# Two chained cross-attention layers: five warm-up matmuls at the start instead of thirteen

### What is the reference?

```python
# layer 0: the last 298 context rows are "image" tokens, the first 77 are text
q = x @ Wq; text, ip = ctx[:, :77], ctx[:, 77:]
text_out = softmax(q_h @ (text @ Wk)_h.T / 4) @ (text @ Wv)_h
text_probs = softmax(q @ (text @ Wk).T / 4)              # over all channels
sem = (text_probs @ text) @ ip.T / 4
ip_probs = softmax(q_h @ (ip @ Wk_ip)_h.T / 4 + 0.5 * sem) * spatial_mask
x = (text_out + ip_probs @ (ip @ Wv_ip)_h) @ Wout + bout + x
# layer 1: the last 8 context rows are image tokens, 4 of them dummies; the mask comes from boxes
q = x @ w_q; text, ip = ctx[:, :-8], ctx[:, -8:]
out = softmax(q_h @ (text @ w_k)_h.T / 4) @ (text @ w_v)_h
out += softmax(q_h @ (ip @ w_k_ip)_h.T / 4 + mask) @ (ip @ w_v_ip)_h
return out @ w_out + b_out + x
```

### What was edited?

The count of the warm-up matmuls goes from 13 to 5. Nothing else changes: not their operands, nor the waits before and after them, nor the list of steps.

```diff
@@ -327,7 +327,7 @@
                    pv[0][:, :], pv[1][:, :]]
         ZEROED = len(cleared) + 1
         MASK_STEPS = 8
-        WARM = 13
+        WARM = 5
 
         LATE = 5
 
```

### Where does the old version spend its time?

The page is one execution under the profiler, slowest core; times in us unless marked ns, Lnnn a source line. Parts: engine busy times, 40 slices in busy tenths (PEclk is TensorE's granted clock), DMA queues, the critical chain, the costliest instruction groups (busy, mean ns, idle before and its releaser), DMA issues.

```text
span 287.4 us, 7259 instructions; the slowest of 8 cores (285.2 to 287.4 us)
## 1 busy us (share of the span) xinstructions
PE 277.8 (97%) x2850; PEld 243.1 (85%) x2850; DVE 185.4 (65%) x572; ACT 135.6 (47%) x306; POOL 54.2 (19%) x105
## 2 busy tenths in 40 slices
PE   7999999999999999999999999999999999899997
PEld 4799997669999889889999889889888988787875
DVE  3648688651459798644397879553689885027733
ACT  2456416744322666833323776643131385345650
POOL 1804910000283000000490000002470001040000
DMA  6995846697464204834472415115481002651001
GB/s 156 293 314 127 197 55 182 168 254 164 109 153 126 64 4 105 198 83 99 107 179 48 150 35 119 43 44 117 102 204 42 4 24 41 145 130 36 2 5 40
DMA packets 21764, 32.10 MB, mean 112 GB/s; under 512 B 5564, under 2 KB 17306, under 8 KB 21723
## 3 DMA queue, kind: packets, MB, share of 16 engines
q1 hardware_dynamic: 17154, 22.66, 30.7%
q0 software_dynamic: 3552, 7.83, 12.3%
q10 hardware_dynamic: 1024, 1.15, 1.4%
HBM read 11.93 MB, written 0.57 MB: 44 GB/s over the span
## 4 chain that ended last, share of the span: by engine, by line
PE 71%; DMA 15%; ACT 6%; DVE 5%; issue 2%; SPq 1%; POOL 0%; ACTq 0%; DVEq 0%
PE ring_banks L1001 38%; PE outputs_pair L1154 9%; PE ring_banks L1131 8%; PE ring_banks L1115 8%; PE ring_banks L1011 4%; DMA prob<-in_w_v_ip_dram 4%; DMA w_whole<-in_w_v_ip_dram 3%; DMA prob<-in_w_k_text_dram 3%; ACT prob L603 2%; DMA q_st<-max_rows 2%; DMA out_dram<-x_mid 2%; PE outputs_pair L1115 2%; PE ring_banks L1262 2%; DVE row_max L792 2%; DMA k_st<-k_lo 1%
## 5 line engine op out<-in xcount | busy, mean ns | idle before, releaser
L1001 PE MATMUL ring_banks<-w_hi,ctx_hi 128*125 128x320 f32 (+1 forms) x128 | 41.7, 325 | 0.5 <-ACT val L523 0.2
L1131 PE MATMUL ring_banks<-q_st,k_st 103*125 103x224 f32 x240 | 39.9, 285 | 0.5 <-DMA q_st<-max_rows 0.2
L809 DVE TENSOR_TENSOR prob<-ring_banks,semT 125x448 f32<-125x448 f32 x60 | 34.4, 619 | 8.8 <-PE ring_banks L1131 8.0
L1001 PE MATMUL ring_banks<-w_hi,ctx_lo 128*125 128x320 f32 (+1 forms) x128 | 39.6, 309 | 0.0
L1001 PE MATMUL ring_banks<-w_lo,ctx_hi 128*125 128x320 f32 (+1 forms) x128 | 39.6, 309 | 0.0
L1154 PE MATMUL outputs_pair<-prob,val 125*17 125x112 f32 x1280 | 37.4, 260 | 1.0 <-ACT prob L603 0.6
L603 ACT ACTIVATE prob<-prob 125x448 f32<-125x448 f32 x60 | 32.8, 577 | 11.8 <-DVE prob L809 11.4
L1115 PE MATMUL ring_banks<-k_st,q_st 96*112 96x376 f32 (+1 forms) x130 | 36.8, 354 | 1.5 <-ACT max_rows L523 0.4
L1131 PEld LDWEIGHTS ring_banks<-q_st,k_st 103*125 103x125 f32 x240 | 33.3, 188 | 4.8 <-issue 2.9
L797 DVE CUSTOM_DVE_ANT_0 ring_banks<-ring_banks,sem_f 112x298 f32<-112x298 f32 x80 | 37.3, 466 | 0.0
L1154 PEld LDWEIGHTS outputs_pair<-prob,val 125*17 125x17 f32 x1280 | 28.6, 97 | 7.4 <-ACT prob L603 3.0
(11 more groups left out here) (141 smaller groups left out, 485.4 us busy)
## 6 DMA issues: line engine op xcount, KB each, us to landing
ctx_in<-in_ctxT_dram SPq DMA_DIRECT2D x4, 752.0 KB, 6.3
k_st<-k_hi POOLq DMA_DIRECT2D x16, 141.0 KB, 2.8
k_st<-k_hi SPq DMA_DIRECT2D x16, 141.0 KB, 3.0
q_st<-q_hi SPq DMA_DIRECT2D x24, 84.0 KB, 2.2
k_st<-k_hi POOLq DMA_DIRECT2D x16, 94.0 KB, 2.4
k_st<-k_hi SPq DMA_DIRECT2D x16, 94.0 KB, 2.2
q_st<-q_hi SPq DMA_DIRECT2D x24, 56.0 KB, 2.3
wq<-in_Wq_dram SPq DMA_DIRECT2D x2, 576.0 KB, 12.2
```

The lines of the kernel that those rows point to most:

```text
L809: nc.vector.tensor_tensor(prob[0:CT, n % 2, c * GROUP_W:(c + 1) * GROUP_W].rearrange("p (h s) -> p h s", h=4), bank(b, "exp", 0, g, c)[0:C ...
L1001: last = nc.tensor.matmul(dst, *terms[t], start=(t == 0), stop=(t == n - 1))
L1131: last = nc.tensor.matmul(t[0:CT, r * PAIR_W:r * PAIR_W + PAIR_W], k_st[place][0:K_EXP, p, c * CT:c * CT + CT], q_st[place][0:K_EXP, p, :] ...
```

### What were the times without the change?

| what | value |
|---|---|
| time, median of 3 runs | 290.72 us (289.93 to 291.55) |
| profiled execution's own time | 289.22 us |
| its span on the slowest core (core 1) | 287.4 us (cores: 285.2 to 287.4) |
| PE busy | 277.8 us, 97% |
| PE weight loads busy | 243.1 us, 85% |
| DVE, ACT, POOL busy | 65%, 47%, 19% |
| chain that ended last | PE 71%, DMA 15%, ACT 6%, DVE 5% |
| mean granted TensorE clock, each core | 1.00 |

### What happened to the run time?

The kernel now needs 1.2% more time.

| what | before | after |
|---|---|---|
| time, median of 4 runs each | 290.38 us (289.93 to 291.55) | 294.39 us (291.91 to 295.42) |
| ratio | | 1.0122 (95% interval 1.0083 to 1.0161) |
| profiled execution's own time | 289.22 us | 295.13 us |
| spans of the 8 cores | 285.2 to 287.4 us | 286.2 to 293.3 us |
| mean granted TensorE clock | 1.000 on all | 0.982 to 0.994 |

The page after, slowest core (core 4): header, TensorE's busy share, and its share and granted clock in 40 slices.

The account below looks back on a forecast made before the run. The prediction took TensorE to bound the kernel. It added 2.5 us for the half-speed clock at the start: 290.7 + 2.5 = 293.2 us, range 291.0 to 294.4.

Parts of the forecast that it names:

- start term: First real products after the warm-ups: half-speed clock loses 1.5 to 2.9 us, taken as 2.5 us on the slowest core.
- the warm-up is off the path: Kernel start: on core 1 the first product still waits 0.61 us after the warm-up passes before its weights load.
- fewer of them free nothing: Kernel start: eight fewer warm-ups gain no time, as the first product waits for loaded and split weights.
- the clock would be low when the real products begin: After about 5 us of TensorE idle: half speed for 3 to 6 us, losing 1.5 to 2.9 us.
- the full engine passes this loss on to the end, but for 0.4 us: Behind the start: TensorE has next to no gaps, so at most about 0.4 us of the loss may vanish.

### Why was the prediction right in direction, right in size by luck, and missed most of the cause?

**The forecast was 293.2 us (291.0 to 294.4), slower; measured were 294.39 us, at the upper edge of the range, 1.22% slower.** The main cause was not in the forecast: eight warm-ups fewer are 32 TensorE instructions fewer, and that moved a fetch of TensorE's instructions into a data transfer that TensorE waits for. This is worth 3.2 to 3.6 us. The start as a whole was worth about 0.4 us, where the forecast had 2.5. A start term that was too large stood in for a cause that was missing, so the number is luck: by the start alone the time would have been about 290.4 + 0.4 = 290.8 us, just below the range.

**That the warm-up is off the path and that fewer of them free nothing held on four of the eight cores only.** The forecast read it from the slowest core, core 1. There, and on cores 2, 4 and 7, the first product's weights began to load 0.23 us after VectorE had ended the split of the first weight into high and low part, before as after the change. On cores 0, 3, 5 and 6 of the kernel before, that load began 0.50 to 1.65 us after the end of the split, and only with the last warm-up pass, so the warm-ups held the first product up by 0.3 to 1.4 us. From core 3's timeline, before (line 714 is the split):

```profile
7.17 4.22 PEld L1199 LDWEIGHTS ring_banks<-rowT 128*112 128x112 f32 x15 [0.25 <-issue]
9.01 0.82 DVE L714 TENSOR_TENSOR w_lo<-prob,w_hi 128x640 fp32r<-128x640 f32 x1 [0.25 <-ACT w_hi L532]
11.49 0.15 PEld L1001 LDWEIGHTS ring_banks<-w_hi,ctx_hi 128*78 128x78 f32 x1
```

In the profiled execution with five warm-ups it is 0.23 us on all eight, and on those four cores the first product came 0.5 to 1.3 us earlier. So the change also gave something back, which the forecast had put at nothing.

**That the clock would be low when the real products begin, and cost 1.5 to 2.9 us, held for the stretch itself.** On all eight cores the granted clock was 0.50 (1.2 GHz) when the products began or within 0.2 us of it, after 3.6 to 5.8 us of idle, and it was back at 1.00 (2.4 GHz) 2.7 to 5.7 us after the first product. The stretch from the first product to the first query product grew from 7.1 to 9.1 us, by 2.0 us. By the Trainium skill ("TensorE: Matmul & The Clock Gate", "What's actually happening") the low clock is the default and activity lifts it; this trace agrees, as the clock was low behind the idle stretch and rose while the products ran, which started 0.27 us apart at the low level and 0.15 us at the high one.

**That the full engine passes this loss on to the end, but for 0.4 us, was the step that was mis-sized: 2.5 us were forecast.** By 193 us the median core was 1.4 us behind, not 2.0: the first product had come 0.2 us earlier, and some 0.4 us came back in the stretch behind the start. In the time of the kernel, which is that of the slowest core, it was worth less still. With five warm-ups, the half-clock start, and 32 idle instructions behind the warm-ups, the kernel took 290.10 us against 289.48: a ratio of 1.0013 (0.9985 to 1.0040), 0.4 us, and 1.2 us at most. The median span of a core over these executions was 287.0 us against 286.2. How much of the start's 2.0 us the earlier first product paid for, and how much was absorbed later, was not isolated.

**The largest term was missing: when TensorE's instructions are fetched.** TensorE's instructions come in blocks of 16 KB by a DMA, 23 in the run, and with 32 instructions fewer the 16th of these fetches moved from 196 to 199 us to 206 to 210 us. There it met a 56 KB transfer of stacked queries that TensorE waits for. Where the fetch began within 1.72 us of the transfer's issue, one of the transfer's 16 packets started only as the instruction packet ended, and the transfer took 3.0 to 3.8 us to land instead of 1.9. TensorE stood idle for 1.35 to 2.1 us on four of the eight cores, and on three of them the granted clock then fell to 0.50 once more. On the slowest core the 33.7 us stretch around it (from about 193 to 227 us) became 37.1 us, 3.4 us more: about 1.9 us of it the wait, the rest the half clock. One such core among eight sets the time of the kernel.

**Both directions were measured.** With five warm-ups and the 32 instructions put back as idle waits, the loss went from 1.22% to 0.13%. With the clock kept at full speed by eight wide warm-ups, but as few instructions as in the changed kernel, the kernel was 1.14% slower, the stall on seven cores; the same kernel with 32 idle instructions more had a ratio of 0.9991 (0.9958 to 1.0023), and no stall. So the instruction count is worth 1.1 to 1.2%, 3.2 to 3.6 us. With five warm-ups and the count as changed, but the queries' transfer issued 4 us earlier, the ratio was 1.0055: this one collision is worth some 1.9 us of it.

**What stays open.** The last kernel still lost 1.6 us, 1.2 us more than the one with the count put back. Whether that is the other fetches, which stood elsewhere in it too, or noise (1.0031 to 1.0079 against 0.9985 to 1.0040) was not resolved. Nor was why the block's fetch moved by as much as it did: the instruction at which TensorE stood when it came lies 87 to 99 records further on in the trace after, core against core, beside the 32 that are missing. And on two cores the sixteenth packet had been due at about 1.3 us, before the recorded start of the fetch at 1.52 and 1.72 us; what held it until then no run shows. Lastly, in two of 27 executions of the kernel before (292.4 and 292.7 us) one core was some 4 us longer than usual, at a mean clock of 0.988; no trace of them was kept, so whether such a collision happens there at times is not known.

### What carries over to other kernels?

When a change alters how many instructions an engine executes, every later fetch of its instructions falls at another place of the program, and where an engine has no slack one of them may land on a transfer that it waits for. Before a loss or a gain of about 1% is put down to what the edit meant to do, compare the landing times of the awaited transfers and the places of the instruction packets in both traces, and time the kernel once with the count put back by instructions that do nothing. A transfer that lands just in time (here, in the kernel before, within about 0.1 us of its reader being free) is the one to issue earlier. And whether a step is off the path is to be read on all cores, not on the slowest alone.

### What did the runs show of the hardware that was not expected?

- A fetch of one 16 KB block of instructions, a packet of 0.9 to 1.5 us there, made a 56 KB transfer land in 2.9 to 3.8 us instead of 1.9 on eleven cores of two profiled kernels, always when it began 0.85 to 1.72 us after the transfer's issue, and never in the five cases at 1.77 to 1.88 us. In all eleven, fifteen of the transfer's 16 packets had started by 1.33 us, and the sixteenth started within 0.02 us of the end of the instruction packet; in the 29 other profiled cases (five kernels) all 16 had started by 1.33 us. The Trainium skill ("Runtime: NRT & Kernel Launch", "Instruction fetch mechanics") says that instructions come in 16 KiB blocks of 256 by a DMA queue of the sequencer's own, and that crossing a block is mostly hidden. The block size agrees: 23 fetches for some 5,900 instructions. But the data transfer beside it was held up, and TensorE waited for that.
- Late in the kernel, an idle time of 1.24 to 2.1 us was enough for TensorE's clock to fall from 1.00 to 0.50 on nine of the eleven cores that had one; on core 5 of the changed kernel it stayed up after 1.35 us, and on core 0 it fell after 1.36 us. The length of the idle time does not decide it alone: in the kernel with eight wide warm-ups and the count as changed, the clock fell after 1.24 us on one core and stayed up after 1.30 us on another.
- The granted clock reads 1.00 in the first microseconds of every profile, though the warm-up passes there start 0.56 us apart, half the rate that they have later. So ahead of the first change of the clock in the record, the durations tell the clock, not that column.
